# A rebuilt loop for a sparse attention: a start from the spread of the scores, three threshold steps, filler products, and another order of the two units

### What is the reference?

```python
def sparsemax(x):
    x = x - jnp.max(x, axis=-1, keepdims=True)
    zs = -jnp.sort(-x, axis=-1)
    ...
    cssv = jnp.cumsum(zs, axis=-1) - 1.0
    support = zs > cssv / rho
    k = jnp.maximum(jnp.sum(support, axis=-1, keepdims=True), 1)
    tau = jnp.take_along_axis(cssv, k - 1, axis=-1) / k.astype(x.dtype)
    return jnp.clip(x - tau, 0.0)
...
scores = jnp.einsum('bhqd,bhkd->bhqk', qh, kh) * scale
attn = sparsemax(scores)
out = jnp.einsum('bhqk,bhkd->bhqd', attn, vh)
...
x = x + jnp.tanh(g_xattn[0]) * _L0_xattn_ref(_layernorm(x, axis=-1), ctx_1024, ctx_1024, ...)
x = x + jnp.tanh(g_ffn[0]) * _L0_ffn_ref(_layernorm(x, axis=-1), ...)
```

### What was edited?

The linear first step goes. Ahead of the loop a spread of the scores of each row is computed: products of the keys with themselves, masked by head, times the queries, summed by head, then the square root by logarithm and exponential. A start of 1.02 times that spread less 0.035 enters the scores with the products that make them (`minusb`, `gm`). Three steps remain, all by the count; the first of them works on bfloat16 relus, the others on float32.

The final sums move into the next batch, and `fl` has one column for a batch. VectorE takes unit 0's next relu between the steps of the two units. TensorE lowers unit 0, does other work (`window`), and lowers unit 1; in that place stand the final sums, the flags, the values, the projection or filler products of ones (`keep_warm`), and two filler products stand between the sums of the units. The tables of the next attention move from VectorE to GpSimd. Behind the loop the normalizations are interleaved with the values and the projection of the last two batches. New helpers not shown copy the keys' transposes and their masked products; waits and semaphores follow the new counts.

```diff
-GUESS = (-0.0336, 0.0332)
-EVALS = 4
+GUESS = (-0.035, 1.02)
+EVALS = 3
+TURNS = EVALS + 1
...
+            def spreads_of_scores():
+                for h in range(2):
+                    pe.wait_ge(cm_s, h + 1)
+                    pe.wait_ge(qb_s, h + 1)
+                    for b in range(4 * h, 4 * h + 4):
+                        m = pe.matmul(ps[:, 2 + h, b % 4 * 128:b % 4 * 128 + 128], cm[:, b, :], qb[:, b * S:b * S + S], start=True, stop=True)
+                    m.then_inc(cq_ps, 1)
+                for h in range(2):
+                    pe.wait_ge(zq_s, h + 1)
+                    pe.matmul(ps[:, 6 + h, :], same[:], zq[:, h * HALF:h * HALF + HALF], start=True, stop=True).then_inc(r2_ps, 1)
...
             def gaps(b, u):
                 pe.wait_ge(qm_s, b + 1)
                 if b:
-                    pe.wait_ge(ra_s[u], 5 * b)
-                    pe.wait_ge(rv_s[u], 5 * b)
+                    pe.wait_ge(ra_s[u], TURNS * b)
+                    pe.wait_ge(rv_s[u], TURNS * b)
                 for i in (2 * u, 2 * u + 1):
                     rows = slice(32 * i, 32 * i + 32)
-                    m = pe.matmul(ps[0:SK, i, :], kc[rows, b, :], qm[rows, b % 4, :, :].rearrange("p j s -> p (j s)"), start=True, stop=True)
+                    pe.matmul(ps[0:SK, i, :], kc[rows, b, :], qm[rows, b % 4, :, :].rearrange("p j s -> p (j s)"), start=True, stop=False)
+                pe.wait_ge(gm_s, b + 1)
+                for i in (2 * u, 2 * u + 1):
+                    rows = slice(32 * i, 32 * i + 32)
+                    m = pe.matmul(ps[0:SK, i, :], minusb[rows, :], gm[rows, b % 4, :, :].rearrange("p j s -> p (j s)"), start=False, stop=True)
                 m.then_inc(st_ps[u], 1)
 
             def sums(b, u, e):
...
-                n = SK if e == EVALS else SK + 1
-                w = oneb if e < 2 else ones
+                pe.wait_ge(ra_s[u], TURNS * b + e + 1)
+                pe.wait_ge(rv_s[u], TURNS * b + e + 1)
+                src, w = (rb, oneb) if e == 0 else (rf, ones)
...
+                    pe.matmul(ps[32 * c:32 * c + 32, 4 + u, 0:256], w[0:SK + 1, 0:32], src[0:SK + 1, u, c * 256:c * 256 + 256], start=True, stop=True)
+                pe.wait_ge(in_s[u], EVALS * b + e + 1)
+                for c in range(4):
+                    m = pe.matmul(ps[32 * c:32 * c + 32, 4 + u, 256:512], oneb[0:SK, :], ib[0:SK, u, c * 256:c * 256 + 256], start=True, stop=True)
+                m.then_inc(sum_ps[u], 1)
...
+            def final_sums(b):
+                for u in range(2):
+                    pe.wait_ge(ra_s[u], TURNS * (b + 1))
+                    pe.wait_ge(rv_s[u], TURNS * (b + 1))
+                pe.wait_ge(fl_s, b)
+                pe.wait_ge(o4_s, max(0, b - 1))
+                for u in range(2):
                     for c in range(4):
...
+                        at = u * 1024 + c * 256
+                        m = pe.matmul(ps[32 * c:32 * c + 32, 6, u * 256:u * 256 + 256], ones[0:SK, 0:32], pT[0:SK, b % (2 * GROUP), at:at + 256],
+                                      start=True, stop=True)
+                m.then_inc(fs_ps, 1)
...
+            def keep_warm(bank, n):
+
+                for i in range(n):
+                    pe.matmul(ps[:, bank, 256:512], warm[:, 0:128], warm[:], start=True, stop=True)
+
+            def window(b, e):
+
+                if e == 0:
+                    if b:
+                        final_sums(b - 1)
+                    else:
+                        keep_warm(7, 4)
+                elif b >= GROUP and b % 2 == 0:
+                    if e == 1:
+                        pe.wait_ge(y_s, 1 + b - GROUP)
+                        keep_warm(7, 3)
+                        flags(b // GROUP - 1)
+                    elif e == 2:
+                        sparse_values(b - GROUP)
+                    else:
+                        sparse_project(b - GROUP)
+                elif b >= GROUP:
+                    if e == 1:
+                        sparse_values(b - GROUP)
+                    elif e == 2:
+                        sparse_project(b - GROUP)
+                elif e < EVALS:
+                    keep_warm(7, 4)
+
             def attention_sparse():
+                keys_turned()
                 sparse_queries()
-                pe.wait_ge(init_g, 9)
-                pe.wait_ge(kc_s, 1)
+                ln_done(pe, LN_A[0] + 1)
+                keys_squared()
+                spreads_of_scores()
+                pe.wait_ge(init_g, 12)
+                pe.wait_ge(cm_s, 2)
+                pe.wait_ge(zq_s, 2)
                 pe.wait_ge(vall_s, 2)
                 pe.wait_ge(qall_s, 2)
                 for u in range(2):
                     gaps(0, u)
                 for b in range(B):
                     for e in range(EVALS):
-                        for u in range(2):
-                            sums(b, u, e)
-                        for u in range(2):
-                            lower(b, u, e)
-                        if b and b % GROUP == 0 and e == 1:
-                            flags(b // GROUP - 1)
-                        if b >= GROUP and e == 2:
-                            sparse_values(b - GROUP)
-                        if b >= GROUP and e == 3:
-                            sparse_project(b - GROUP)
-                    for u in range(2):
-                        sums(b, u, EVALS)
+                        sums(b, 0, e)
+                        keep_warm(5, 2)
+                        sums(b, 1, e)
+                        lower(b, 0, e)
+                        window(b, e)
+                        lower(b, 1, e)
+                    window(b, EVALS)
                     if b + 1 < B:
                         for u in range(2):
                             gaps(b + 1, u)
+                final_sums(B - 1)
+                for u in (LN_C, LN_C + 1):
+                    center_unit(u)
                 flags(B // GROUP - 1)
-                for b in range(B - GROUP, B):
-                    sparse_values(b)
-                    sparse_project(b)
-                layernorm(LN_C, lambda i: [pe.wait_ge(s, 5 * B) for s in (*ra_s, *rv_s)])
+                for u in (LN_C, LN_C + 1):
+                    spread_unit(u)
+                pe.wait_ge(x_rdy, 1)
+                pe.wait_ge(xn_s, LN_C + 1)
+                center_unit(LN_F[0])
+                sparse_values(B - 2, 5)
+                sparse_values(B - 1)
+                spread_unit(LN_F[0])
+                sparse_project(B - 2)
+                sparse_project(B - 1)
+                pe.wait_ge(x_rdy, 2)
+                pe.wait_ge(xn_s, LN_C + 2)
+                center_unit(LN_F[0] + 1)
+                spread_unit(LN_F[0] + 1)
...
+            def sparse_guess(h):
+                act.wait_ge(r2_s, h + 1)
+                half = sd[:, h * HALF:h * HALF + HALF]
+                act.activation(half, half, ACT.Ln, scale=8 ** -0.5 / SK, bias=tiny[:, 0:1]).then_inc(gl_s, 1)
+                act.wait_ge(gl_s, h + 1)
+                act.activation(half, half, ACT.Exp, scale=0.5).then_inc(gd_s, 1)
...
+            def misfit(b):
+                act.wait_ge(fs_ps, b + 1)
+                act.wait_ge(fl_s, b)
+                act.activation(junk[:], ps[:, 6, :], ACT.Square, bias=minus[:, 0:1], accum_out=fl[:, b:b + 1]).then_inc(fl_s, 1)
...
             def attention_sparse():
                 sparse_queries()
-                act.wait_ge(init_g, 9)
+                act.wait_ge(init_g, 12)
                 for b in range(B):
+                    late = b >= GROUP
                     for e in range(EVALS):
+                        rest(b, 0, e)
+                        if e == 0 and late and b % 2:
+                            sparse_projected(b - GROUP - 1)
+                        if e == 1 and b:
+                            misfit(b - 1)
+                        if e == 2 and late and b % 2:
+                            weighed(b - GROUP)
+                        rest(b, 1, e)
                         for u in range(2):
-                            rest(b, u, e)
-                        if b >= GROUP and e == 3:
-                            weighed(b - GROUP)
-                        if e:
-                            for u in range(2):
-                                shares(b, u, e)
-                    for u in range(2):
-                        rest(b, u, EVALS)
-                    if b >= GROUP:
+                            shares(b, u, e)
+                    rest(b, 0, EVALS)
+                    if late and b % 2:
                         sparse_projected(b - GROUP)
-                    for u in range(2):
-                        misfit(b, u)
-                for b in range(B - GROUP, B):
-                    weighed(b)
-                    sparse_projected(b)
-                layernorm(LN_C)
+                    if late and b % 2 == 0:
+                        weighed(b - GROUP)
+                    rest(b, 1, EVALS)
+                misfit(B - 1)
```

(178 more changed lines are left out.)

68 lines of the change are left out of this document (22 added, 46 removed).

### Where does the old version spend its time?

How to read it: one execution, slowest core, us unless ns; L and a number is a source line. 1 busy time by engine, 2 the same in 40 slices (tenths; PEclk the granted TensorE clock), 3 DMA queues, 4 the chain that set the end, 5 groups by cost and what they waited for, 6 DMA issues and landing times.

```text
span 1036.9 us, 14828 instructions
## 1 busy us (share of the span) xinstructions
PE 911.6 (88%) x5090; PEld 621.6 (60%) x5112; DVE 682.3 (66%) x963; ACT 538.0 (52%) x941; POOL 312.0 (30%) x240
## 2 busy tenths in 40 slices
PE   6878787875999978879999999997899999788887
PEld 3434444443777646647888855885676468556665
DVE  3655554516899735547887756654998488458886
ACT  4545454533566533345555554444566456446664
POOL 4000000012455232253555201222463034405661
PEclk8556666668999989989999999999999999979999
DMA  7000000001010100010010000000111000101100
GB/s 250 1 2 1 1 1 2 1 1 46 24 46 23 61 0 2 1 61 30 31 61 0 31 1 1 2 2 31 31 31 41 0 1 1 33 10 41 40 0 21
DMA packets 7113, 24.93 MB, mean 24 GB/s; under 512 B 1424, under 2 KB 1808, under 8 KB 6800
## 3 DMA queue, kind: packets, MB, share of 16 engines
q1 hardware_dynamic: 7056, 24.19, 6.9%
HBM read 23.66 MB, written 0.52 MB: 23 GB/s over the span
## 4 chain that ended last, share of the span: by engine, by line
PE 66%; DVE 17%; ACT 7%; issue 6%; DVEq 1%; POOL 1%; another core or an unknown queue 1%; DMA 0%; ACTq 0%; SPq 0%; POOLq 0%
PE ps L774 6%; PE ps L776 5%; PE ps L775 5%; PE ps L590 5%; DVE hl L1726 4%; PE ps L580 4%; PE ps L788 4%; PE ps L790 3%; PE ps L789 3%; PE ps L357 2%; PE ps L435 2%; PE ps L453 2%; PE ps L405 2%; PE ps L501 2%; PE ps L674 2%
## 5 line engine op out<-in xcount | busy, mean ns | idle before, releaser
L1726 DVE TENSOR_TENSOR hl<-hb,hh 128x512 fp32r<-128x512 f32 x208 | 208.7, 1010 | 21.7 <-ACT hh L1128 20.5
L774 PE MATMUL ps<-xh,Wh 128*128 128x512 f32 x352 | 153.6, 436 | 9.5 <-DVE hb L1712 5.8
L1242 POOL CAST Wh<-W 128x512 fp32r<-128x512 f32 (+2 forms) x64 | 51.2, 800 | 335.5 <-PE ps L776 137.9
L776 PE MATMUL ps<-xh,Wl 128*128 128x512 f32 x352 | 140.8, 400 | 0.0
L775 PE MATMUL ps<-xl,Wh 128*128 128x512 f32 x352 | 140.1, 398 | 0.0
L1108 ACT ACTIVATE gs<-ps 128x512 f32<-128x512 f32 x112 | 67.0, 599 | 92.0 <-PE ps L776 92.0
L1128 ACT ACTIVATE hh<-hb 128x512 fp32r<-128x512 f32 x176 | 109.8, 624 | 7.9 <-DVE hb L1712 3.8
L1712 DVE TENSOR_TENSOR hb<-ps,gs 128x512 f32<-128x512 f32 x112 | 77.1, 689 | 43.0 <-ACT gs L1108 40.7
L1244 POOL TENSOR_TENSOR Wl<-W,Wh 128x512 fp32r<-128x512 f32 (+2 forms) x64 | 102.1, 1595 | 5.1
L788 PE MATMUL ps<-hh,Wh 128*128 128x512 f32 x208 | 85.0, 408 | 18.1 <-DVE hl L1726 18.0
L1252 POOL TENSOR_TENSOR x<-x,tt 128x512 f32<-128x512 f32 x56 | 79.4, 1419 | 67.4 <-DVE tt L1741 37.5
(11 more groups left out here) (228 smaller groups left out, 1624.5 us busy)
## 6 DMA issues: line engine op xcount, KB each, us to landing
W<-in_w SPq DMA_DIRECT2D x8, 768.0 KB, 4.3
W<-in_w SPq DMA_DIRECT2D x8, 576.0 KB, 3.8
W<-in_w SPq DMA_DIRECT2D x8, 512.0 KB, 3.3
W<-in_w SPq DMA_DIRECT2D x8, 384.0 KB, 3.0
wa<-in_wa SPq DMA_DIRECT2D x1, 2048.0 KB, 10.5
wa<-in_wa SPq DMA_DIRECT2D x1, 1024.0 KB, 12.5
x<-in_x SPq DMA_DIRECT2D x1, 512.0 KB, 3.6
wa<-in_wa SPq DMA_DIRECT2D x2, 256.0 KB, 4.5
```

The source lines that it names most:

```text
L774: pe.matmul(o, Wh[p][:, ws], xh[:, hs], start=True, stop=False)
L776: m = pe.matmul(o, Wl[p][:, ws], xh[:, hs], start=False, stop=True)
L1726: v.tensor_tensor(hl[:, i % 4, :], hb[:, i % 4, :], hh[:, i % 4, :].bitcast(F32), ALU.subtract).then_inc(hl_s, 1)
```

### What were the times without the change?

| | |
|---|---|
| median of 3 runs | 1040.13 us (1039.43 to 1040.48) |
| profiled execution: time | 1039.03 us |
| profiled execution: span | 1036.9 us |
| mean granted clock of TensorE, share of full speed | 0.893 |
| busy in the span: TensorE | 911.6 us (88%) |
| busy in the span: VectorE | 682.3 us (66%) |
| busy in the span: ScalarE | 538.0 us (52%) |
| busy in the span: GpSimd | 312.0 us (30%) |

### What did the forecast say?

With filler raising the clock, the chain of relu, sums, Ln, Exp, step and lowering bounds the loop. Eight batches save 48 us, minus 5.5 ahead, plus 11 behind: 53.5 saved, so 986 us, range 967 to 1,012.

### Faster or slower?

The kernel now needs 3.4% less time.

The changed kernel took 1003.19 us (median of 4 runs, 1001.51 to 1008.74) against 1039.82 us before: a ratio of 0.9656, with a 95% interval of 0.9618 to 0.9694. The profiled execution took 1002.67 us, with a span of 1000.7 us.

What follows compares the result with a forecast made beforehand.

Steps and rivals of the forecast that it cites:

- The start from the spread, ahead of the loop: Ahead of the loop, an added chain of products, copies, Ln, Exp and two GpSimd passes costs some 5.5 us.
- The stretch behind the loop: From flags to first expert product, 31.4 us before; tables on GpSimd and earlier normalization save about 11 us.
- The dropped first step: Gap products to second relu, 3.5 us in one batch, shrinks to one relu's wait: 2.0 us saved a batch.
- The end of the batch, the step that failed: Last relu to next gap products, 4.15 us: final sums and projection move into next batch, leaving about 1.5, 2.7 saved.
- The three steps and the clock: The loop's three remaining steps: filler raises the clock, pace near 5.2 us a step, 1.3 us saved against an average batch.
- VectorE's order: In the three steps, relus no longer wait for both units; part of the 1.3 us saved against an average batch.
- The rival, low clock in the loop, about 1,010 us: Filler leaves the loop's clock low, TensorE itself is the bound and saves only half: about 1,010 us; no chance given.
- The rival, the slow loop behind the verdict: Three steps miss the tolerance in one pair; its 40-round fallback costs about 1,100 us, ending near 2,090; slower 0.07.

### Why was the prediction right, and where it was not?

The time fell by 36.6 us, from 1039.82 to 1003.19 us. The main cause is TensorE's clock in the loop. With the filler products left out and all else changed, the kernel took 1026.35 us: so the filler brings about 23 us, which is most of the gain, and the rebuilt loop with its ends about 14 us. It does so through the clock: an odd batch that met the high clock without filler took 16.4 us, no longer than with it, and the other batches without it took 21.9 to 25.9 us at granted clocks of 0.50 to 0.64.

The forecast was 986 us in a range of 967 to 1,012, so direction and range held, and the gain was two thirds of the forecast 53.5 us. The loop, split by place in the batch and summed over its eight batches in the two profiled executions, shows where the forecast missed:

| part of a batch | before, us | after, us | saved | forecast |
|---|---|---|---|---|
| score products to the first relu whose sums count the keys | 32.5 | 12.5 | 20.0 | 16 |
| from that relu to the last one of unit 0: three steps | 135.7 | 126.6 | 9.1 | 10.4 |
| from the last relu of unit 0 to the next score products (at the end of the loop: to the last flags) | 31.0 | 24.7 | 6.3 | 21.6 |
| the loop | 199.1 | 163.7 | 35.4 | 48 |

Point by point:

- **The start from the spread, ahead of the loop.** Forecast 5.5 us more; measured 5.2 us (first score product at 24.05 instead of 18.81 us). Right.
- **The stretch behind the loop.** Forecast 11 us less; measured 12.6 us (18.8 instead of 31.4 us from the last flags to the first expert product). Right.
- **The dropped first step.** Forecast 2.0 us a batch, from one batch in which this part took 3.5 us; measured 2.5 us, as it took 4.9 us in the first three batches of the kernel before. More than forecast.
- **The end of the batch, the step that failed.** The forecast moved the final sums and the projection out of this place in every batch and saved 2.7 us (4.15 to about 1.5) eight times. Measured are 0.8 us a batch. Where no projection stands there and the clock is high, the end takes 1.69 us, near the forecast. But in batches 2, 4 and 6 the change leaves the projection there (`window` with `e == EVALS`), and their ends take 3.78 to 4.04 us, where they took 3.52 to 4.36 us. And the kernel before had no projection yet in its first two batches, whose ends took 2.97 us and not 4.15. The clock has a share too: with twelve filler products in the wait for the verdict batch 4 stood at a granted clock of 1.00, and its end took 2.86 us instead of 3.78, still far from 1.5. The ends of batches 3 and 4 in the timeline of the changed kernel, relu to score products:

```profile
99.92 0.69 DVE L1627 TENSOR_SCALAR pT<-ps 77x512 f32<-77x512 f32 x1 [0.79 <-PE ps L650]
100.53 0.41 DVE L1637 SCALAR_TENSOR_TENSOR dlt<-rcp,ps 128x256 fp32r<-128x256 f32 x1
100.99 0.69 PE L650 MATMUL ps<-dlt,pick 128*77 128x256 f32 x4 [0.21 <-DVE dlt L1637]
101.61 1.08 PE L616 MATMUL ps<-qm,kc 32*77 32x512 f32 x4
...
117.83 0.69 DVE L1627 TENSOR_SCALAR pT<-ps 77x512 f32<-77x512 f32 x1 [0.79 <-PE ps L650]
...
119.72 1.96 PE L674 MATMUL ps<-o,wo 128*128 128x128 f32 x8
121.61 1.51 PE L616 MATMUL ps<-qm,kc 32*77 32x512 f32 x8
```

And the end of batch 0 in that of the kernel before:

```profile
38.28 0.69 DVE L1439 TENSOR_SCALAR pT<-ps 77x512 f32<-77x512 f32 x1
...
41.25 2.00 PE L568 MATMUL ps<-qm,kc 32*77 32x512 f32 x8
```

- **The three steps and the clock: the right number by luck.** The forecast let the filler raise the clock for the whole loop, after which the chain of relu, sums, Ln, Exp, step and lowering would set a pace near 5.2 us a step, 1.3 us a batch less than on average before (it took 24.8 us for that average batch, which is 24.9). Measured are 1.1 us a batch and 5.3 us a step on average. But that average mixes two levels: in batch 3, at a granted clock of 0.99, the three steps took 13.8 us, 4.6 us each and faster than forecast; in batches 1, 5 and 7, at 0.60, 0.59 and 0.69, they took 17.1 to 18.3 us, 5.7 to 6.1 us each. The filler raised the clock, but it didn't hold, and its faster and slower steps about made up for each other. Batches 1, 5 and 7 took 21.1, 22.0 and 21.7 us in all, where batch 3 took 16.9 us: 14 us together. So, as an estimate from these batches, the loop at the high clock throughout would have given about 49 us (35.4 and 14), close to the forecast 48, but by faster steps and not by the end of the batch. With more filler in every step the granted clock of batches 1, 3 and 5 was 1.00, they took 16.6 to 17.2 us, and the kernel took 994.7 us.
- **VectorE's order.** The forecast held that relus that no longer wait for both units help. They don't: with the old order alone put back the kernel took 997.9 us against 1005.1 us of the changed kernel on the same chip, so this part of the change costs some 7 us. The steps themselves are alike at the high clock (4.64 us in the old order, 4.72 us in the new one). At the end of a batch the new order has VectorE take unit 0's last relu first and unit 1's last step behind it; TensorE waits for that step to lower unit 1 (the row at 100.99 us above) and starts the next score products only then. With the old order put back they start 0.83 us after unit 0's last relu, in the new order 1.69 us, both at the high clock. In the four batches without a projection there this made 4.2 us, some of it by the low clock in two of them; against it stands the first step of a batch, 4.11 us in the old order and 3.86 us in the new one. What else the order costs was not told apart from the clock, and the profiled executions differ by 4.9 us in a stage that the order doesn't touch (last section).
- **The rival, low clock in the loop, about 1,010 us.** This was the right rival. An execution of the changed kernel in which five of the eight batches stood at 0.50 to 0.64 took 1014.6 us, and without filler, with seven batches there, the kernel took 1026 us.
- **The rival, the slow loop behind the verdict.** It didn't happen: the verdict of batch 4 goes on after an idle time of 1.57 us on VectorE.
- **Behind the first expert product** nothing was forecast, and the profiled execution lost 6.5 us there. 4.9 us of it lie in the third attention, which isn't touched (last section).

What lets the clock fall was narrowed, not settled. It isn't the wait for the verdict alone: with its register load and branch taken out the kernel took 1008 us and batch 5 still 22.2 us; with twelve filler products in that wait the clock stood high to the end of batch 4, but the kernel took 1012 us and batch 5 still 21.7 us. Nor does it take a long idle stretch. Here is TensorE ahead of the first fall inside the loop, in the timeline of the changed kernel:

```profile
42.47 0.70 PE L650 MATMUL ps<-dlt,pick 128*77 128x256 f32 x4 [0.65 <-DVE dlt L1637]
...
46.89 0.29 PE L631 MATMUL ps<-ib,oneb 77*32 77x256 bf16 x4 [0.20 <-DVE ib L1632]
47.56 1.14 PE L650 MATMUL ps<-dlt,pick 128*77 128x256 f32 x4 [0.38 <-DVE dlt L1637]
48.63 1.94 PE L643 MATMUL ps<-pT,const 77*32 77x256 f32 x16
```

From the row at 42.47 us on no idle time of TensorE is longer than 0.65 us, and at 47.56 us the four products take 1.14 us instead of 0.70. The Trainium skill, in "TensorE: Matmul & The Clock Gate", section "A second HAM failure mode: psum-queue depth-cycling", tells of a kernel whose TensorE idles briefly and often between groups of products, and whose clock swings between its two levels for that; the trace agrees with that picture, with idle times of 0.20 to 0.65 us ahead of this fall. A reading that fits most of the loop is that the high clock undoes itself: at 2.4 GHz the products finish early and TensorE waits for VectorE and ScalarE (13.80 of 16.87 us busy in batch 3), at 1.2 GHz it is busy nearly all the time (20.37 of 21.99 us in batch 5), and then the clock rises again. This isn't shown, and batch 3 speaks against it as the whole cause: the clock stayed high through it and most of batch 4, from 85 to 119 us.

### What carries over to other kernels?

Where a loop's chain passes through TensorE between short operations of other engines, read the granted clock by stage before anything else: the same batch took 16.9 or 22.0 us here, and cheap products that nobody reads brought 23 us, and more of them 10 us more. A gain computed at the high clock has to be weighed with the share of the loop that will get it. A saving read from one batch has to be checked against the others before it is counted eight times, and against the place where the new code puts each piece of work: the end of the batch gave 6.3 us instead of 21.6. An order that lets one unit go ahead can make another wait: here it held back the last lowering of unit 1, and with it the next batch.

### What did the runs show of the hardware that was not expected?

The spread between executions goes with the clock. Seven runs of the changed kernel on one chip took 1000.04 to 1014.55 us, with mean granted clocks of 0.940 and 0.915 at these two ends, where eleven runs of the kernel before lay between 1037.54 and 1041.64 us. Batch 0 is an example: 24.05 to 43.10 us in one execution, 19.05 us; and in another, of the same kernel, 21.67 us:

```profile
25.02 2.55 PE L616 MATMUL ps<-qm,kc 32*77 32x512 f32 x6 [1.73 <-ACT vall L1094]
...
46.69 1.08 PE L616 MATMUL ps<-qm,kc 32*77 32x512 f32 x4
```

In the first the clock rose at about 34 us, in the other at about 45.6 us. The Trainium skill, in "TensorE: Matmul & The Clock Gate", section "What's actually happening", says that the chip's watch on TensorE's activity runs on its own and isn't started by the kernel, so that the moment of the change differs from run to run, by about half a microsecond where it was measured; the traces agree that it differs, but here by more than ten.

The same shows far from the change. Between the normalization ahead of the third attention and the one behind it the changed kernel's profiled execution took 103.74 us:

```profile
573.16 0.69 DVE L1496 TENSOR_TENSOR xn<-ps,rstd 128x512 f32<-128x512 f32 x1 [1.44 <-ACT rstd L978]
...
676.90 0.69 DVE L1496 TENSOR_TENSOR xn<-ps,rstd 128x512 f32<-128x512 f32 x1 [3.46 <-ACT rstd L978]
```

With VectorE's old order it took 98.86 us, as in the kernel before:

```profile
571.48 0.69 DVE L1496 TENSOR_TENSOR xn<-ps,rstd 128x512 f32<-128x512 f32 x1 [1.44 <-ACT rstd L978]
...
670.34 0.69 DVE L1496 TENSOR_TENSOR xn<-ps,rstd 128x512 f32<-128x512 f32 x1 [3.46 <-ACT rstd L978]
```

In the first of the two the granted clock was 0.83 from 600 to 620 us, where most stretches of that attention have 1.00. All nine profiled executions have one of these two times, to 0.1 us: the shorter in five, the longer in four. So an execution can lose 5 us by the clock in a stage that no change touches, and such a difference is not to be explained by what that stage does. Both profiled executions of the changed kernel have the longer time and both with VectorE's old order the shorter; whether that is chance stays open.
